# Graph attention on eight cores: the last two source tiles masked in halves, the closing stage in parts of four, two and two tiles

### Which function is being tuned?

```python
h_prime = (x @ weight.T).reshape(n, heads, f_out)
alpha_src = jnp.sum(h_prime * att_src, axis=-1)
alpha_dst = jnp.sum(h_prime * att_dst, axis=-1)
C = alpha_src[None, :, :] + alpha_dst[:, None, :]
adj_t = adj_matrix.T[..., None]
tau = adj_t * jnp.exp(jnp.maximum(0.2 * C, C))
tau_sum = jnp.sum(tau, axis=1, keepdims=True)
att_weights = tau / tau_sum
z = jnp.einsum('mnh,nhf->mhf', adj_t * att_weights, h_prime)
...
x = _layernorm(x + z.reshape(n, heads * f_out) + bias, axis=-1)
```

### What does the change do?

Source tiles 62 and 63 are now masked in two steps each: first the destinations 0 to 511 of tile 62, then of 63, then 512 to 1,023 of 62 and of 63, with two heads on ScalarE and two on VectorE in each of these steps (tile 63 had three on ScalarE before). TensorE takes the steps in that order, and the block-by-block order of the last four tiles is gone. The closing stage has three parts, of blocks 0 to 3, 4 and 5, and 6 and 7; the moments of the first two parts come after the attention of the second.

```diff
-PART = 2
-LAST_BY_TILE = 4
+HALVED = 2
+PARTS = ((0, 4), (4, 6), (6, 8))
...
+    NPART = len(PARTS)
+    STEPS = NT + HALVED
...
         def act_heads(i):
+            if i >= NT - HALVED:
+                return 2
             return FIRST_HEADS[i] if i < len(FIRST_HEADS) else ACT_HEADS[i % len(ACT_HEADS)]
 
+        def tile_of(i):
+            return i if i < NT else i - HALVED
+
+        def nodes_of(i):
+
+            if i < NT - HALVED:
+                return slice(0, ND)
+            return slice(0, ND // 2) if i < NT else slice(ND // 2, ND)
...
             residual(0)
             residual(1)
             power(0)
-            residual(2)
             power(1)
             power(2)
-            power(3)
...
-            for jt in range(NT - LAST_BY_TILE):
-                tile_ready(jt)
-                for t in range(DT):
-                    products(jt, t)
-            for t in range(DT):
-                for jt in range(NT - LAST_BY_TILE, NT):
-                    if t == 0:
-                        tile_ready(jt)
-                    products(jt, t)
+            for i in range(STEPS):
+                tile_ready(i)
+                for t in range(nodes_of(i).start // P, nodes_of(i).stop // P):
+                    products(tile_of(i), t)
...
                 for h in range(act_heads(i)):
-                    op = act.activation(masks[:, i % RING, h, :], d_rows[:, h, :], ACT.Relu,
-                                        bias=s_all[:, i, h:h + 1], saturate=False)
+                    op = act.activation(masks[:, tile % RING, h, nodes], d_rows[:, h, nodes], ACT.Relu,
+                                        bias=s_all[:, tile, h:h + 1], saturate=False)
...
-                return dve.tensor_scalar(masks[:, i % RING, h, :], d_rows[:, h, :],
-                                         s_all[:, i, h:h + 1], 0.0, ALU.add, ALU.is_gt, saturate=False)
+                tile, nodes = tile_of(i), nodes_of(i)
+                return dve.tensor_scalar(masks[:, tile % RING, h, nodes], d_rows[:, h, nodes],
+                                         s_all[:, tile, h:h + 1], 0.0, ALU.add, ALU.is_gt, saturate=False)
...
-                dve.tensor_tensor(mask_words[:, slot, 0:HEADS, :], mask_words[:, slot, 0:HEADS, :],
-                                  adj_words[:, i % ADJ_RING, :, :].to_broadcast([P, HEADS, ND // 4]),
+                dve.tensor_tensor(mask_words[:, slot, 0:HEADS, words], mask_words[:, slot, 0:HEADS, words],
+                                  adj_words[:, place, :, words].to_broadcast([P, HEADS, words.stop - words.start]),
                                   ALU.bitwise_and).then_inc(masks_ready, 1)
...
-            other_edges(NT - 1)
-            keep_edges(NT - 1)
-            for k in range(NPART):
-                if k >= 2:
-                    moments(k - 2)
-                if k == NPART - 1:
-                    moments(k - 1)
-                attention(k)
+            other_edges(STEPS - 1)
+            keep_edges(STEPS - 1)
+            attention(0)
+            attention(1)
+            moments(0)
+            moments(1)
+            attention(2)
             residual_last()
```

More of the change, by code:

```diff
@@ L70, in gat_resnorm @@
     NH = ND // BANK
-    NPART = DT // PART
+    NPART = len(PARTS)
+    STEPS = NT + HALVED
     assert K == P and HF == P and ND == CHUNK * P and HEADS == 4 and SUMS <= BANK and DT == 8
     assert NCH == 8 and HEADS * NT <= 256 and EXT <= 136
-    assert NT % RING == 0 and NT % ADJ_RING == 0 and RING <= ADJ_RING and LAST_BY_TILE <= RING
+    assert NT % RING == 0 and NT % ADJ_RING == 0 and RING <= ADJ_RING and HALVED <= RING
     assert (NT - X_TILE) * HEADS * SPAN * 2 >= NCH * ND * 4 and GROUPS[-1][0] * CHUNK <= X_TILE
@@ L207, in act_heads @@
         def act_heads(i):
+            if i >= NT - HALVED:
+                return 2
             return FIRST_HEADS[i] if i < len(FIRST_HEADS) else ACT_HEADS[i % len(ACT_HEADS)]
-        def by_scalar(i):
-            return sum(act_heads(j) > 0 for j in range(i + 1))
+        def tile_of(i):
[4 more added lines that the diff above has]
+            return slice(0, ND // 2) if i < NT else slice(ND // 2, ND)
         def rows_needed(h):
@@ L218, in part @@
         def part(k):
-            return slice(k * PART, (k + 1) * PART)
+            return slice(*PARTS[k])
         def piece(n):
@@ L249, in _ @@
                     sp.wait_ge(norm_by_vector, 1)
-                sp.dma_start(out[k * PART * P:(k + 1) * PART * P, :].rearrange("(t p) k -> p t k", p=P),
+                sp.dma_start(out[PARTS[k][0] * P:PARTS[k][1] * P, :].rearrange("(t p) k -> p t k", p=P),
                              y[:, part(k), :]).then_inc(stored, 16)
@@ L274, in _ @@
                 gp.dma_start(adj8[:, i % ADJ_RING, :], adj[i * P:(i + 1) * P, :]).then_inc(adj_in[i % ADJ_RING], 16)
-            gp.wait_ge(masks_ready, NT)
+            gp.wait_ge(masks_ready, STEPS)
             gp.wait_ge(own_in, 32)
@@ L382, in products @@
                     mm.then_inc(sums_done, 1)
-                elif t == DT - 1:
+                elif t == DT - 1 and jt < NT - HALVED:
                     mm.then_inc(tile_used, 1)
@@ L387, in tile_ready @@
                 pe.wait_ge(masks_ready, jt + 1)
-                if jt % PIECE == 0:
+                if jt < NT and jt % PIECE == 0:
                     pe.wait_ge(rest_done, 2 * (jt // PIECE) + 2)
@@ L413, in compare @@
             def compare(i):
+                tile, nodes = tile_of(i), nodes_of(i)
                 if i >= RING:
-                    act.wait_ge(tile_used, i - RING + 1)
-                act.wait_ge(s_ready, group_of(i) + 1)
+                    act.wait_ge(tile_used, tile - RING + 1)
+                act.wait_ge(s_ready, group_of(tile) + 1)
                 if i == 0:
@@ L459, in _ @@
                  "e": exponentials, "q": own_exponentials, "h": high, "c": compare}[what[0]](int(what[1:] or 0))
-            for i in range(EARLY_STEPS, NT):
+            for i in range(EARLY_STEPS, STEPS):
                 compare(i)
@@ L509, in compare @@
                 if i >= RING:
-                    dve.wait_ge(tile_used, i - RING + 1)
-                dve.wait_ge(s_ready, group_of(i) + 1)
+                    dve.wait_ge(tile_used, tile_of(i) - RING + 1)
+                dve.wait_ge(s_ready, group_of(tile_of(i)) + 1)
                 for h in range(act_heads(i), HEADS - (i in early)):
@@ L514, in compare, with words_of @@
                 op.then_inc(cmp_v, 1)
+            def words_of(i):
+                return slice(nodes_of(i).start // 4, nodes_of(i).stop // 4)
             def other_edges(i):
-                slot = i % RING
+                tile, words = tile_of(i), words_of(i)
+                slot, place = tile % RING, tile % ADJ_RING
                 dve.wait_ge(cmp_v, i + 1)
                 if act_heads(i) > OWN:
[L520 to L524, removed]
+                    dve.wait_ge(cmp_s, i + 1)
+                dve.wait_ge(adj_in[place], 16 * (tile // ADJ_RING + 1))
+                dve.scalar_tensor_tensor(out=mask_words[:, slot, HEADS:HEADS + OWN_HEADS, words],
+                                         in0=mask_words[:, slot, OWN:HEADS, words], scalar=EDGE_WORD,
+                                         in1=adj_words[:, place, :, words].to_broadcast([P, OWN_HEADS, words.stop - words.start]),
+                                         op0=ALU.bitwise_xor,
                                          op1=ALU.bitwise_and).then_inc(others_ready, 1)
             def keep_edges(i):
-                slot = i % RING
+                slot, place, words = tile_of(i) % RING, tile_of(i) % ADJ_RING, words_of(i)
                 dve.wait_ge(others_ready, i + 1)
-                dve.wait_ge(cmp_s, by_scalar(i))
-                dve.tensor_tensor(mask_words[:, slot, 0:HEADS, :], mask_words[:, slot, 0:HEADS, :],
-                                  adj_words[:, i % ADJ_RING, :, :].to_broadcast([P, HEADS, ND // 4]),
+                dve.wait_ge(cmp_s, i + 1)
+                dve.tensor_tensor(mask_words[:, slot, 0:HEADS, words], mask_words[:, slot, 0:HEADS, words],
+                                  adj_words[:, place, :, words].to_broadcast([P, HEADS, words.stop - words.start]),
                                   ALU.bitwise_and).then_inc(masks_ready, 1)
@@ L624, in attention @@
                 tiles = part(k)
+                n = tiles.stop - tiles.start
                 dve.wait_ge(sums_done, tiles.stop)
@@ L630, in attention @@
                                   q_own[:, tiles, 0:OWN].rearrange("p t (h o) -> p t h o", o=1)
-                                  .to_broadcast([P, PART, OWN, V]), ALU.mult)
+                                  .to_broadcast([P, n, OWN, V]), ALU.mult)
                 dve.wait_ge(epi, k * EPI + 1)
@@ L634, in attention @@
                                   q_own[:, tiles, OWN:HEADS].rearrange("p t (h o) -> p t h o", o=1)
```

(6 more changed lines are left out.)

### What did one profiled run look like?

The page is one execution under the profiler, slowest core; times in us unless marked ns, Lnnn a source line. Parts: engine busy times, 40 slices in busy tenths (PEclk is TensorE's granted clock), DMA queues, the critical chain, the costliest instruction groups (busy, mean ns, idle before and its releaser), DMA issues.

```text
span 247.9 us, 11676 instructions; the slowest of 8 cores (244.1 to 247.9 us)
## 1 busy us (share of the span) xinstructions
PE 211.5 (85%) x5335; PEld 203.9 (82%) x5335; DVE 225.6 (91%) x366; ACT 203.2 (82%) x226; POOL 53.4 (22%) x93
## 2 busy tenths in 40 slices
PE   0899894698999899999999999899999999939900
PEld 0748783698999899999998999899999999929900
DVE  0789999999999999999999999999999999974880
ACT  2078789796999999999999999999999999970030
POOL 2009500111321111122222123123220000003451
PEclk9999997999999999999999999999999999986975
DMA  5996999978677766767775666657662000000011
GB/s 88 280 329 42 66 83 79 88 109 70 49 61 47 49 47 48 55 53 45 50 54 45 47 52 47 50 46 47 50 46 21 7 3 3 5 0 3 3 47 38
DMA packets 13264, 14.56 MB, mean 59 GB/s; under 512 B 1568, under 2 KB 12192, under 8 KB 13216
## 3 DMA queue, kind: packets, MB, share of 16 engines
q0 software_dynamic: 9216, 8.39, 48.7%
q1 hardware_dynamic: 3712, 5.44, 7.9%
q10 hardware_dynamic: 288, 0.00, 0.1%
HBM read 38.47 MB, written 0.52 MB: 157 GB/s over the span
## 4 chain that ended last, share of the span: by engine, by line
ACT 58%; DVE 15%; issue 10%; DMA 8%; PE 3%; SPq 2%; POOL 1%; POOLq 0%; ACTq 0%; DVEq 0%
ACT masks L420 55%; DMA feat<-in_xT 5%; ACT feat L427 4%; DMA adj<-in_adj 3%; DVE val L537 2%; DVE masks L531 2%; DVE feat L544 2%; PE ps L369 2%; SPq L240 1%; DVE masks L498 1%; DVE feat L575 1%; DVE masks L522 1%; PE ps L379 1%; DVE feat L571 1%; DVE stats L667 1%
## 5 line engine op out<-in xcount | busy, mean ns | idle before, releaser
L369 PE MATMUL ps<-feat,masks 128*128 128x66 f16 x3072 | 179.8, 195 | 11.2 <-DVE masks L531 5.1
L420 ACT ACTIVATE masks<-d_rows,s_all 128x1024 fp8e4<-128x1024 f32 x162 | 170.2, 1139 | 0.1
L369 PEld LDWEIGHTS ps<-feat,masks 128*128 128x128 fp8e4 x3072 | 140.3, 99 | 13.2 <-DVE masks L531 6.8
L379 PE MATMUL ps<-feat,adj 128*128 128x99 f16 x1024 | 131.6, 210 | 3.7 <-issue 3.7
L376 PE MATMUL ps<-feat,masks 128*128 128x66 f16 x1024 | 116.8, 195 | 0.0
L531 DVE TENSOR_TENSOR masks<-masks,adj 128x1024 uint32<-128x1024 uint32 x64 | 77.7, 1216 | 1.7 <-ACT masks L420 1.7
L274 POOL DMA_DIRECT2D adj<-in_adj x64 | 42.8, 672 | 138.8 <-PE ps L379 122.8
L379 PEld LDWEIGHTS ps<-feat,adj 128*128 128x128 fp8e4 x1024 | 66.0, 97 | 4.1 <-issue 4.1
L498 DVE TENSOR_SCALAR masks<-d_rows,s_all 128x1024 fp8e4<-128x1024 f32 x94 | 68.0, 747 | 0.1
L376 PEld LDWEIGHTS ps<-feat,masks 128*128 128x128 fp8e4 x1024 | 67.6, 99 | 0.1
L522 DVE SCALAR_TENSOR_TENSOR masks<-masks,adj 128x256 uint32<-128x256 uint32 x64 | 26.9, 420 | 0.6 <-DMA adj<-in_adj 0.5
(11 more groups left out here) (66 smaller groups left out, 49.8 us busy)
## 6 DMA issues: line engine op xcount, KB each, us to landing
adj<-in_adj POOLq DMA_DIRECT2D x64, 128.0 KB, 4.7
feat<-in_xT SPq DMA_DIRECT2D x8, 512.0 KB, 10.7
xb<-in_x_own SPq DMA_DIRECT2D x1, 512.0 KB, 5.9
out_rows<-hs SPq DMA_DIRECT2D x4, 128.0 KB, 1.8
w_nat<-in_w_nat SPq DMA_DIRECT2D x1, 64.0 KB, 2.5
w_ext<-in_w_t SPq DMA_DIRECT2D x1, 64.0 KB, 3.4
bias_rows<-in_bias SPq DMA_DIRECT2D x1, 64.0 KB, 8.8
att<-in_att_src ACTq DMA_DIRECT2D x1, 0.5 KB, 2.8
```

The costliest lines, as they stand in the source:

```text
L369: pe.matmul(ps[:, t, h * HALF:(h + 1) * HALF], masks[:, slot, h, nodes], feat[:, jt, h, level * HALF:(level + 1) * HALF], start=jt == 0 an ...
L379: mm = pe.matmul(ps[:, t, ALONE:SHARED], adj8[:, jt % ADJ_RING, nodes], by_level[:, jt, level, 1, 0:OWN, :], start=False, stop=jt == NT - ...
L420: op = act.activation(masks[:, i % RING, h, :], d_rows[:, h, :], ACT.Relu, bias=s_all[:, i, h:h + 1], saturate=False)
```

### How long did it take before?

| | |
|---|---|
| Time, median of 3 | 250.3 us (249.43 to 250.42) |
| The profiled execution: own time, span | 249.91 us, 247.9 us (core 0, the slowest) |
| Spans of cores 0 to 7 | 247.9, 244.1, 247.3, 245.2, 246.3, 247.3, 246.0, 244.4 us |
| Busy on core 0: TensorE, VectorE, ScalarE | 85%, 91%, 82% |
| Mean granted TensorE clock, core 0 and core 4 | 0.960, 0.963 of full speed |
| Chain that ended last | ScalarE 58%, VectorE 15%, issue 10%, DMA 8%, TensorE 3% |

### Faster or slower?

New time over old: 1.0161, so slower.

The changed kernel takes 254.69 us (median of 4, 252.76 to 256.08) against 250.36 us before (249.43 to 250.53): a ratio of 1.0161, 95% interval 1.0117 to 1.0204. It is slower by about 4.3 us.

The account below looks back on a forecast made before the run. The slowest core was taken to set the time, now core 4 with TensorE behind the masks: 231.1 us plus a bare closing stage of 18.9 gave span 250.0, time 252.4. Predicted 252.2 us, range 248.0 to 253.8.

Parts of the forecast that it names:

- 16.1 us from there to the end of the span: Slowest core after TensorE's last product: the closing chain, starting at 231.1 us and taking 18.9, ends the span at 250.0.
- the waits of TensorE for the last masks would go: Core 0, last tiles: waits of 1.62 and 2.54 us vanish, so TensorE ends near 228.5 us, not 235.5.
- The core that is in time: Core 0, where TensorE keeps up with the masks: span would end at 244.6 us instead of 247.9.
- the change only reorders where TensorE is behind the masks: Core 4: no wait is removed; nothing is finished until 231.1 us, so its span ends at 250.0 instead of 246.3.
- half masks would not hold up the closing stage: VectorE's masks of the last tiles: more instructions, but ending near 223.3 us, before the sums it waits for.
- The closing chain on VectorE: Closing stage after 24 of 32 blocks: parts 3.9 and 2.6, moments 1.2 and 0.7, last part 10.5; 18.9 us.
- the part of four blocks: First part of the closing stage on VectorE: estimated at some 3.9 us, from 2.6 for a part of two.
- the part of two behind it: Second part of the closing stage on VectorE: 2.6 us, as a part of two took before.
- TensorE's end on the slowest core: Core 4, products of the last four tiles: TensorE busy until 233.9 us, 32 blocks of ten matmuls from 222.9.
- 2.4 us were added from span to time: From slowest core's span to kernel time: span of 250.0 us became a time of 252.4.
- The strongest way to the other side: TensorE behind on core 4 only in that execution, otherwise every core like core 0: time 247.0 us; faster given 0.22.

### Why the prediction had the direction and missed the size

The main cause of the 4.3 us: TensorE takes the last four tiles tile by tile instead of block by block, so the destination sums come late and together, and the closing stage of some 20 us can no longer run beneath the products. The end of the span moved from 12.4 to 16.9 us after TensorE's last matmul, on every one of eight cores. With this order alone in the kernel before, the distance was 18.7 us and the time 257.2 (250.66 for the kernel before on that chip); with the block order put back in the changed kernel it was 14.1 us and 252.3. The 4.5 us are made up of three steps between runs: +6.3 for the order (12.4 to 18.7); -1.4 for the half masks, which let blocks 0 to 3 finish ahead of the rest (18.7 to 17.3, the latter with half masks and parts of two); and -0.4 for the parts of four, two and two (17.3 to 16.9).

The prediction added up the time of the slowest core as the end of TensorE on a late core, 233.9 us, and 16.1 us from there to the end of the span: 250.0. Both terms were too small. Step by step:

- That the waits of TensorE for the last masks would go: right. They were 1.6 and 2.5 us on the slowest core before and are nil on all eight after. So is what they brought with them, the lower clock right behind (0.50 from 223 to 226 us on that core). The core that is in time was put at 244.6 us with TensorE's end at 228.5; the fastest core after had 244.9 and 228.05.
- That cores differ, and that the change only reorders where TensorE is behind the masks: right. It decided the sign. With two of ten matmuls left out of each block, so that TensorE was never behind, the same change was 2.0 us faster (249.4 to 247.4).
- That half masks would not hold up the closing stage: right. With only them left of the change the kernel took 250.75 us against 250.66.
- The closing chain on VectorE, from its start to the end of the span, put at 18.9 us with 3.9 for the part of four blocks: 19.6 measured. The part of four took 3.94 us and the last part to the end 10.5, as said. The miss is in the part of two behind it, 3.3 us instead of 2.6, where one small instruction of VectorE took 0.96 us instead of 0.22 while GpSimd worked beside it. This term was 0.7 us too small.
- TensorE's end on the slowest core, taken as 233.9 us from the one traced execution before: this step failed, and it is the larger miss. In the profiled execution after it was near (234.1), but the slowest spans of the other three were 253.7, 253.8 and 252.1 us. If their end too lay 16.9 us after the last product, TensorE ended at 235.2 to 236.9 there, and at about 236.0 on the median of the four; these have no trace, so this is worked out and not seen. The other runs' traces hold such ends (236.2 us on the slowest core with the tile order alone in the kernel before, 237.2 with only the closing stage of the changed kernel put back). I took the lateness of one core in one execution for the worst of eight cores in all executions, about 2.1 us too little. It would have been safer to take the whole distance: 4.5 us more behind TensorE, on a slowest core that is behind, is 4.5 us more; 4.3 was measured.

With both misses the slowest span is about 252.9 us instead of 250.0, and yet the time came out only 2.3 us over the 252.4 that the sum gave. The rest is a small error the other way: 2.4 us were added from span to time, and the four executions show 1.7 to 2.4, mostly 1.8.

Why lateness is so uneven also has rows. In the traced execution of the changed kernel TensorE stood idle on every core at the same place of the program, about 60 us in, and got out of it at 58.5 us on the fastest core and at 62.4 on the slowest. The four cores that ended late (last product at 232.6 us or later) are the four that were then granted the least clock: 0.50, 0.50, 0.63 and 0.86 on the average of 63 to 67 us, against 0.94 to 1.00 on the others. For the slowest core against the fastest that is 3.9 us from the idle time and about 2.4 from the clock, and its TensorE ended 6.1 us later. It made nothing up on the way: from 80 to 220 us the two show 3902 and 3911 matmuls. Why the idle time ends at other times on other cores isn't known; the profile names no cause for it, and no run changed it. How long it is does not by itself decide the clock (after 4.07 and 4.84 us it was 0.50, after 3.00 us 0.63, after 3.55 us 0.94). By the spans, which cores are late differs from one execution to the next. The kernel before hid this: late cores ended in it 12.4 us after their last product, and cores in time lost up to 4.2 us in waiting for masks and some more to the lower clock, so that all eight spans lay between 244.1 and 247.9 us.

The strongest way to the other side, that the late core belonged to that execution and all would be like the core that waits (247.0 us), didn't come about: in the profiled execution of the changed kernel four of eight cores had their last product at 232.6 us or later, and its lowest time of four was 252.76 us.

### What carries over to other kernels?

The order in which a producer finishes its outputs is worth as much as its speed: a block-by-block order over the last few tiles lets a long closing stage run beneath the products, and a reordering that takes the producer's waits away may bare that stage. For the time of the slowest of many cores, look at every core's trace, sort them by which engine is behind, and price the change on the worst of each sort; one execution shows too mild a worst. The measure to watch is the distance from the last product to the end of the span: it was the same to 0.1 us on all eight cores, in the kernel before and in the changed one, though the spans of the latter lay 6 us apart.

### What did the runs show of the hardware?

VectorE and GpSimd seem to stand in each other's way where both read SBUF, the on-chip memory. In the changed kernel, core 0, line 642 (66 elements, both inputs in SBUF) took 0.96 us; the same line took 0.22 in the last part. GpSimd was adding the residual of the part of four at the time, an operation that is 1.26 us long where that of a part of two takes 0.73:

```profile
235.58 1.26 POOL L293 TENSOR_TENSOR hs<-hs,xb 128x512 f32<-128x512 f32 x1 [8.92 <-DVE hs L660]
```

VectorE's instruction ended at 236.92, GpSimd's at 236.84. In the changed kernel with two of ten matmuls left out of each block, where the closing stage starts earlier against GpSimd, the line took 1.57 us (225.73 to 227.30) while GpSimd added the bias to the residual input:

```profile
224.81 2.34 POOL L287 TENSOR_TENSOR xb<-xb,bias_rows 128x1024 f32<-128x1024 f32 x1 [41.28 <-DVE masks L539]
```

Both times the reduction and the multiply in front of it (lines 637 and 638), which take an input from PSUM, kept their durations. The Trainium skill, page "SBUF — State Buffer", section "Who interferes with whom", has it so: a VectorE instruction with two SBUF inputs contends with a GpSimd instruction that reads SBUF. These rows agree. No run moved the GpSimd work away, so that it costs 0.7 us of time is read from the trace and not tested.

A granted clock of 0.81, steady from 100 to 160 us, stood on six of eight cores in one execution of the kernel before with the tile order alone; the other two read 1.00. It comes on pairs of cores (0 and 1, 2 and 3, 4 and 5, 6 and 7): in the six traces from that chip on two, three or all four pairs. In the traces of the kernel before and of the changed kernel no core has a mean clock below 0.95. TensorE issued 536 matmuls there in 20 us against 585, so a clock 19% lower cost 8% of the products; why it cost so little was not tested.

TensorE came out of long idle times at half clock: after 4.07 us without a matmul it was granted 0.50 for about 6 us, with 21 matmuls in a microsecond against 35, and after waits of 1.62 and 2.54 us for the last masks in the kernel before 0.50 again. So a wait can cost more than its length.
